# A decoder layer's cross-attention: another slot table for its side tasks, and a loop body of two batches in place of six

## The chip, the cores and the metric

One core of one Trainium2 chip. The metric is the device time of one execution in microseconds (us), median over several runs. Engines: PE (TensorE; its weight loads are listed apart as PEld), DVE (VectorE), ACT (ScalarE), POOL (GpSimd), and SP, which here only issues DMAs.

## The reference

One decoder layer for 32 batches of 100 rows of width 256: self-attention, cross-attention to a context of 1444 rows, feed-forward, each followed by a residual sum and a layer norm. The change lies in the cross-attention alone:

```python
def _L0_xattn_ref(x, cond, mask, wq, bq, wk, bk, wv, bv, wo, bo):
    q = _w8a8_linear(x, wq, bq).reshape(B, N, H, D).transpose(0, 2, 1, 3)
    k = (cond @ wk.T + bk).reshape(B, L, H, D).transpose(0, 2, 1, 3)
    v = (cond @ wv.T + bv).reshape(B, L, H, D).transpose(0, 2, 1, 3)
    scores = jnp.einsum('bhnd,bhld->bhnl', q, k) * inv_sqrt_d + mask[:, None]
    attn = jax.nn.softmax(scores, axis=-1)
    o = jnp.einsum('bhnl,bhld->bhnd', attn, v)
    o = o.transpose(0, 2, 1, 3).reshape(B, N, C)
    return _w8a8_linear(o, wo, bo)
x = _layernorm(x + _L0_xattn_ref(x, ctx_2048, mask_BxSxS2_ff0, ...), axis=-1)
```

Here B = 32, N = 100, L = 1444, C = 256, H = 16 heads of D = 16. `_w8a8_linear` rounds its input rows and the weights to 8-bit integers with a scale before it multiplies.

## The kernel before, in words

`decoder_layer` runs `self_attention`, `cross_attention` and `feed_forward` one after the other. The change touches `cross_attention` only.

**Turns and rounds.** One batch of cross-attention is one *turn*. A turn has 48 *units* (4 quads of heads times 12 tiles of 128 context rows) in rounds 0 to 47, and rounds -1, 48 and 49 around them. A unit is: PE multiplies the stacked keys `ks` by the stacked queries `qs` into the PSUM bank `unit` (L1285, four heads of 100 columns), ACT takes the exponential into `prob` (L1099) and frees the bank, and PE multiplies `prob` with the values `vaug` into `acc` (L1247), two units at a time in the odd rounds. After the last unit DVE copies `acc` to `oT` (L1438). Two `unit` banks alternate.

**Side tasks.** Everything else is a *task* that `place(u, ...)` puts behind the unit of round u. All engines walk through the same table (`slots`, in `run_turns`), each doing its own part of every task, in order. So the table is the instruction order of PE, DVE, ACT and POOL alike. The tasks of a turn b prepare batch b+1, finish batch b-1, or serve batch b itself:

- `ct` k c: PE turns a third of the context (L1211), ACT copies it to `ctxT` (L1048).
- `ka` k c and `kp` k c: the two halves of a key product on PE (L1130); at `kp` ACT writes the high part (L1057, semaphore `hi_out`) and DVE the rest (L1350), which frees the bank. `km` k c: ACT writes the middle part (L1064, `mid_out`); POOL's part of `kp` then writes the low part (L1003, `parts_out`). POOL waits for the middle part, so that `kp` of POOL runs behind `km` of ACT. There are three thirds k and two halves c, and (2, 1) is the last.
- `va` n and `vp` n: the two halves of the value products on PE (L1137); DVE adds the bias into `vaug` (L1365).
- `qq`, `qx`, `qp`, `qs`: the queries of the next batch: DVE quantises, PE turns, ACT copies, PE multiplies, DVE scales, POOL splits, PE turns, ACT copies.
- `mh` h and `ml` h: the row maximum of head h: PE computes its scores once more into `rowmax` (L1164; 1024 columns for `mh`, 420 for `ml`), and DVE adds the mask and reduces (L1391). `rowmax` is held once, so `mh` h+1 on PE waits for DVE's `mh` h. Heads 8 to 15 are of the current batch and heads 0 to 7 (rounds from `mh` 0 on) of the next one.
- `mr` g: PE turns the maxima of a quad (L1173), ACT copies them into `qs` (L1082). `ma` and `mf`: DVE reduces the mask to a flag, PE turns it; PE reads the flag at round 0 and skips the mask's product under `pe.If` (L1289) when it is zero.
- `eo`, `ex`, `ey`: the end of batch b-1: normalise, quantise, output product, residual, layer norm and store.

**The key chain.** The keys of the next batch reach `ks` by DMA, issued by SP in `stack`. When all six `hi_out` are there, SP issues four DMAs of the high part (L888), four of the middle and four of the low part for heads 0 to 7, four of the high part for heads 8 to 15, waits for the first twelve (`placed[0]`), and copies `ks` within itself by two more DMAs (L894, L896), whose landing is `stacked[0]`. The same again for heads 8 to 15 (`stacked[1]`). On PE:

```python
if kind == "mh" and h % HALF == 0:
    pe.wait_ge(stacked[h // HALF], STACKED * (b + 1))
```

so that `mh` 0 waits for `stacked[0]`. Before it, in `step`, SP loads the context of the batch after next when `ct` (2, 1) is through PE (L875).

**The loop.** `run_turns` does the preparing tasks of batch 0 alone, then turn 0, then `Fori` over 5 bodies of `BODY = 6` turns each, then turn 31. Every engine but SP runs it; SP has a loop of its own, with bodies of two turns.

Of the kernel before, what the change touches and what calls it, by code (L numbers as in the profile page):

```python
# [24 lines left out]
class Banks:  # L25
# [27 lines left out]
    def skip(self, pe, tile, turn):  # L53

        self.wait_empty(pe, tile, turn)
        pe.sem_inc(self.filled[self.bank(tile)], 1)
        pe.sem_inc(self.freed[self.bank(tile)], 1)
# [582 lines left out]
def cross_attention(nc, sems, x1, ctx_in, mask, wq, bq, wkT, bk_in, wvT, bv, wo, bo, x2):  # L640
# [8 lines left out]
    B, N, D = x1.shape  # L649
# [39 lines left out]
    UNITS = NQ * TILES  # L689
    LAG = 2  # L690
    PROBS = 4
    BODY = 6
    HALF = EARLY = H // 2
    slots = {}

    def place(u, *tasks):
        slots.setdefault(u, []).extend(tasks)
# [6 lines left out]


    place(-1, ("ct", 0, 0), ("ct", 0, 1))
    place(0, ("ct", 1, 0), ("ct", 1, 1), ("eo",), ("ma",), ("ct", 2, 0))
    place(1, ("ct", 2, 1), ("ka", 0, 0))
    place(2, ("kp", 0, 0), ("ka", 0, 1), ("ex",), ("kp", 0, 1))
    place(3, ("km", 0, 0))  # L710
    place(4, ("km", 0, 1), ("ey",), ("ka", 1, 0))
    place(5, ("kp", 1, 0), ("mh", 8))
    place(6, ("ml", 8), ("ka", 1, 1))
    place(7, ("mr", 1), ("kp", 1, 1), ("ka", 2, 0), ("km", 1, 0))
    place(8, ("mh", 9), ("kp", 2, 0), ("km", 1, 1), ("ml", 9), ("ka", 2, 1), ("kp", 2, 1), ("km", 2, 0))
    place(9, ("mh", 10), ("va", 0))
    place(10, ("qq",), ("vp", 0))
    place(11, ("km", 2, 1), ("va", 1))
    place(12, ("vp", 1), ("ml", 10))
    place(13, ("mh", 11))  # L720
    place(15, ("qx",), ("ml", 11))
    place(16, ("va", 2), ("mh", 12))
    place(17, ("vp", 2))
    place(19, ("qp",), ("ml", 12), ("mh", 13))
    place(20, ("mr", 2), ("va", 3))
    place(21, ("vp", 3), ("ml", 13), ("va", 4), ("mh", 14))
    place(22, ("vp", 4))
    place(23, ("ml", 14), ("qs", 0))
    place(24, ("mh", 15))
    place(25, ("qs", 1))  # L730
    place(26, ("ml", 15))
    place(28, ("mh", 0))
    place(30, ("ml", 0))
    place(32, ("mf",), ("mh", 1))
    place(33, ("ml", 1))
    place(35, ("mr", 3), ("mh", 2), ("ml", 2))
    place(37, ("mh", 3))
    place(40, ("ml", 3))
    place(42, ("mh", 4))
    place(43, ("ml", 4))  # L740
    place(44, ("mh", 5), ("va", 5), ("ml", 5))
    place(45, ("mh", 6))
    place(46, ("mr", 0), ("ml", 6), ("vp", 5))
    place(49, ("mh", 7), ("ml", 7))
    ROUNDS = range(-1, UNITS + LAG)
    timeline = []
    for u in ROUNDS:
# [6 lines left out]
    def batch_of(task):  # L754

        if task in end_tasks:
            return -1
        if task == ("mr", 0):
            return 1
        return 0 if task[0] in ("mr", "u") or (task[0] in ("mh", "ml") and task[1] >= EARLY) else 1  # L760
# [9 lines left out]
    with ExitStack() as ctx:  # L770
        def sb(name, shape, dt=F32):
            return ctx.enter_context(nc.sbuf_tensor("ca_" + name, shape, dt))
# [44 lines left out]
        qs = sb("qs", [FULL, 2, H, N], BF16)  # L817
# [137 lines left out]
        def run_turns(eng, do_task, do_round, skip=lambda task, turn: None):  # L955

            def turn(b, par, first=False, last=False):
                for u in ROUNDS:
                    do_round(b, par, u)
                    for task in slots.get(u, []):  # L960
                        ahead = batch_of(task)
                        if ahead == -1 and first:
                            skip(task, -1)
                        elif not (ahead == 1 and last):
                            do_task(b + ahead, (par + ahead) % 2, task)

            for task in timeline:
                if batch_of(task) == 1:
                    do_task(0, 0, task)
            turn(0, 0, first=True)  # L970
            with eng.Fori(0, (B - 2) // BODY) as body:
                for n in range(BODY):
                    turn(BODY * body + n + 1, (n + 1) % 2)
            turn(B - 1, 1, last=True)
            for n in range(EARLY):
                skip(("mh", n), B)
            for task in end_tasks:
                do_task(B - 1, 1, task)

        @block.gpsimd  # L980
        def _(pool):
# [14 lines left out]
            def do_task(b, par, task):  # L996
# [24 lines left out]
                elif task[0] == "ey":  # L1021
                    inverse_root(pool, rstd[:], var_eps[:], minus_half[:], moments_done, rstd_done, b)

            run_turns(pool, do_task, lambda b, par, u: None)

        @block.scalar
        def _(act):
# [62 lines left out]
            def do_round(b, par, u):  # L1090
# [6 lines left out]
                if u >= PROBS:  # L1097
                    act.wait_ge(pv_done, UNITS * b + u - PROBS + 1)
                act.activation(prob[0:rows(t), u % PROBS, :], unit[bank][0:rows(t), 0:QUAD * N], ACT.Exp)\  # L1099
                    .then_inc(bc.freed[bank], 1)  # L1100

            run_turns(act, do_task, do_round)

        @block.tensor
        def _(pe):
# [193 lines left out]
            def skip(task, turn):  # L1299
                bm.skip(pe, task, turn)  # L1300

            run_turns(pe, do_task, do_round, skip)


# [717 lines left out]
def decoder_layer(nc, x, context, mask, w_qkv, w_gates, w_out, xwq, xbq, xwkT, xbk, xwvT, xbv, xwo, xbo,  # L2022
                  ln1, ln2, WqT, WkT, WvT, WoT, A, Bm, WinT, WupT, WdownT, out):
    x1 = nc.dram_tensor("x1_scratch", x.shape, F32, kind="Internal").ap()
    x2 = nc.dram_tensor("x2_scratch", x.shape, F32, kind="Internal").ap()
    with ExitStack() as sems:
        self_attention(nc, sems, x, w_qkv, w_gates, w_out, x1)
        cross_attention(nc, sems, x1, context, mask, xwq, xbq, xwkT, xbk, xwvT, xbv, xwo, xbo, x2)
        feed_forward(nc, sems, x2, ln1, ln2, WqT, WkT, WvT, WoT, A, Bm, WinT, WupT, WdownT, out)
# [27 lines left out]
```

## Time and profile before

| | |
|---|---|
| median of 3 runs | 3966.52 us (3963.59 to 3967.56) |
| the profiled execution | 3963.59 us, of which the span is 3961.9 us |
| mean granted TensorE clock | 0.964 |
| PE busy / PEld busy | 92% / 66% |
| DVE / ACT / POOL busy | 66% / 43% / 16% |
| self-attention, cross-attention, feed-forward | some 950, 2250 and 760 us |

Busy shares are means over three stages with different limits. The cross-attention runs from about 982 to 3200 us; a turn in it is read from one DVE copy of `acc` (L1438) to the next. The granted clock is a share of full speed (2.4 GHz); 0.50 is the lower level of 1.2 GHz.

### The profile page before, as it was taken

The numbers are of one execution on the slowest core, as the hardware profiler recorded it, in microseconds if no ns is written. First come the engines' busy times: TensorE is split into PE (matmuls) and PEld (weight loads), VectorE is DVE, ScalarE is ACT, GpSimd is POOL, SyncE is SP. The second block draws the span as 40 slices with busy tenths as digits, with TensorE's granted clock in tenths as the row PEclk, the third lists the DMA queues.
The fourth block names the chain that finished last, engine by engine and source line by source line (L and its number), as shares of the span: only waits on it lengthen the run. The fifth ranks groups of instructions, "written<-read, shape, count | busy, mean of one in ns | idle before, by whom it ended". The sixth has DMA issues, their size and how long they took to land. (4 is left out here: it accounts for less than half of the span.)

```text
span 3961.9 us, 98144 instructions
## 1 busy us (share of the span) xinstructions
PE 3644.2 (92%) x34364; PEld 2611.9 (66%) x34364; DVE 2607.8 (66%) x6225; ACT 1696.4 (43%) x3482; POOL 653.1 (16%) x784
## 2 busy tenths in 40 slices
PE   7999999995899998999899999999999869999998
PEld 6999899985466665566556556665656546666665
DVE  4444444445587777777678777777777756656665
ACT  3222232222355555555455555555555543333332
POOL 0000000002111111111112111111111123322222
PEclk9999999997899999999999999999999979999999
DMA  3000000001655555464555545564646320000000
GB/s 98 14 13 12 4 8 12 12 9 43 115 105 104 107 98 94 98 110 97 97 106 102 105 92 105 101 109 92 112 98 108 68 60 5 13 21 12 12 12 13
DMA packets 121850, 257.28 MB, mean 65 GB/s; under 512 B 18564, under 2 KB 99276, under 8 KB 118364
## 3 DMA queue, kind: packets, MB, share of 16 engines
q1 hardware_dynamic: 113136, 243.95, 32.0%
q10 hardware_dynamic: 8300, 7.69, 0.7%
q8 instruction: 274, 4.49, 0.5%
q14 instruction: 140, 1.15, 0.1%
HBM read 99.79 MB, written 9.83 MB: 28 GB/s over the span
## 5 line engine op out<-in xcount | busy, mean ns | idle before, releaser
L1391 DVE CUSTOM_DVE_ANT_0 ca_rowmax<-ca_rowmax,ca_msk 100x1024 f32<-100x1024 f32 (+1 forms) x1024 | 924.9, 924 | 233.3 <-PE ca_rowmax L1164 227.2
L1099 ACT ACTIVATE ca_prob<-ca_unit 128x400 f32<-128x400 f32 (+1 forms) x1536 | 743.0, 501 | 723.2 <-PE ca_unit L1285 709.3
L1285 PEld LDWEIGHTS ca_unit<-ca_qs,ca_ks 99*128 99x128 bf16 (+1 forms) x6144 | 405.3, 99 | 367.1 <-issue 206.2
L1285 PE MATMUL ca_unit<-ca_qs,ca_ks 99*128 99x100 bf16 (+1 forms) x6144 | 557.4, 210 | 32.5 <-issue 18.0
L1164 PE MATMUL ca_rowmax<-ca_ks,ca_qs 96*100 96x512 bf16 (+1 forms) x1536 | 493.0, 386 | 38.7 <-DVE ca_top L1391 22.4
L1003 POOL TENSOR_TENSOR ca_key_part<-ca_key_rest,ca_key_part 128x512 bf16<-128x512 f32 (+1 forms) x192 | 215.4, 1129 | 1497.0 <-ACT ca_key_part L1064 1496.9
L1137 PE MATMUL ca_ring<-ca_wvT,ca_ctxT 128*128 128x256 f32 (+1 forms) x1536 | 424.3, 399 | 10.1 <-issue 9.2
L1247 PE MATMUL ca_acc<-ca_prob,ca_vaug 128*17 128x100 f32 x12288 | 430.4, 255 | 3.3
L1130 PE MATMUL ca_ring<-ca_ctxT,ca_wkT 128*128 128x512 f32 (+1 forms) x768 | 374.5, 589 | 0.1
L1137 PEld LDWEIGHTS ca_ring<-ca_wvT,ca_ctxT 128*128 128x128 f32 (+1 forms) x1536 | 261.6, 185 | 75.1 <-issue 35.1
L1247 PEld LDWEIGHTS ca_acc<-ca_prob,ca_vaug 128*17 128x17 f32 x12288 | 233.6, 97 | 87.6 <-issue 26.0
L1164 PEld LDWEIGHTS ca_rowmax<-ca_ks,ca_qs 96*100 96x100 bf16 x1536 | 162.2, 126 | 150.9 <-issue 75.1
L313 ACT ACTIVATE sa_capped<-sa_ps 100x400 f32<-100x400 f32 x128 | 64.5, 504 | 402.3 <-PE sa_ps L419 402.3
L1365 DVE TENSOR_TENSOR ca_vaug<-ca_ring,ca_bias_row 128x512 f32<-128x512 f32 (+2 forms) x224 | 134.0, 611 | 85.5 <-PE ca_ring L1137 85.4
L259 POOL TENSOR_SCALAR_AFFINE_SELECT sa_causal<-sa_prob 100x400 f32<-100x400 f32 x128 | 69.3, 542 | 702.0 <-ACT sa_prob L320 702.0
L516 DVE COPY sa_kT<-sa_ps 128x400 f32<-128x400 f32 x128 | 73.5, 574 | 168.4 <-PE sa_ps L88 168.4
L1350 DVE SCALAR_TENSOR_TENSOR ca_key_rest<-ca_ring,ca_bk_col,ca_key_part 128x512 f32<-128x512 f32 (+1 forms) x192 | 137.6, 716 | 69.0 <-ACT ca_key_part L1057 51.0
L1057 ACT ACTIVATE ca_key_part<-ca_ring,ca_bk_col 128x512 bf16<-128x512 f32 (+1 forms) x192 | 127.0, 661 | 120.5 <-PE ca_ring L1130 120.5
L86 PE MATMUL sa_ps<-sa_xT_hi,sa_w_hi 128*128 128x400 f32 x512 | 177.3, 346 | 0.0
L1130 PEld LDWEIGHTS ca_ring<-ca_ctxT,ca_wkT 128*128 128x128 f32 x768 | 127.3, 189 | 75.6 <-issue 34.1
L88 PE MATMUL sa_ps<-sa_xT_hi,sa_w_lo 128*128 128x400 f32 x512 | 175.0, 342 | 0.0
L87 PE MATMUL sa_ps<-sa_xT_lo,sa_w_hi 128*128 128x400 f32 x512 | 174.4, 341 | 0.0
(258 smaller groups left out, 6473.4 us busy)
## 6 DMA issues: line engine op xcount, KB each, us to landing
ca_ks<-ca_key_part SPq DMA_DIRECT2D x768, 90.2 KB, 3.9
ca_ks<-ca_ks SPq DMA_DIRECT2D x64, 722.0 KB, 5.8
ca_ctx<-in_ctx SPq DMA_DIRECT2D x32, 1408.0 KB
ca_ks<-ca_ks SPq DMA_DIRECT2D x64, 361.0 KB, 8.9
ca_msk<-in_mask_BxSxS_ff SPq DMA_DIRECT2D x32, 564.1 KB
sa_w_stage<-in_L_attn_w_qkv SPq DMA_DIRECT2D x12, 512.0 KB, 5.3
sa_x_in<-in_x ACTq DMA_DIRECT2D x8, 400.0 KB
sa_x_res<-in_x SPq DMA_DIRECT2D x8, 400.0 KB
```

The costliest lines, as they stand in the source:

```text
L86: pe.matmul(out, w_hi, x_hi, start=(start and n == 0), stop=False)
L87: pe.matmul(out, w_hi, x_lo, start=False, stop=False)
L88: last = pe.matmul(out, w_lo, x_hi, start=False, stop=(stop and n == len(pairs) - 1))
L1003: pool.tensor_tensor(key_part[:, 2, c, s], key_rest[:, n % 2, 0:w], key_part[:, 1, c, s], ALU.subtract).then_inc(parts_out, 1)
L1099: act.activation(prob[0:rows(t), u % PROBS, :], unit[bank][0:rows(t), 0:QUAD * N], ACT.Exp)\
L1130: return pe.matmul(ring[bn.bank(task)][:, 0:w], wkT_s[:, ci, c * P:(c + 1) * P], ctxT[:, ci, s], start=(ci == 0), stop=(ci == C - 1))
L1137: last = pe.matmul(ring[bn.bank(task)][0:rows(t), j * D:(j + 1) * D], ctxT[:, ci, t * TL:t * TL + rows(t)], wvT_s[:, ci, :], start=(ci == ...
L1164: last = pe.matmul(rowmax[0:N, s0:s1], qs[0:STACK, par, h, :], ks[0:STACK, par, h, s0:s1], start=True, stop=True)
L1247: last = pe.matmul(acc[32 * j:32 * j + DH + 1, g * N:(g + 1) * N], vaug[0:rows(t), par, t, head_at(g * QUAD + j), :], prob[0:rows(t), u % ...
L1285: return pe.matmul(unit[bank][0:rows(t), j * N:(j + 1) * N], ks[:, par, h, s], qs[:, par, h, :], start=(j == 0), stop=True, skip_group_che ...
L1350: dve.scalar_tensor_tensor(key_rest[:, n % 2, 0:w], ring[bank][:, 0:w], bk_col[:, c:c + 1], key_part[:, 0, c, s], ALU.add, ALU.subtract)\
L1391: dve.tensor_tensor_reduce(rowmax[0:N, s0:s1], rowmax[0:N, s0:s1], msk[:, par, s0:s1], 1.0, -3.0e38, ALU.add, ALU.max, top[:, bank, h:h + ...
```

## The change

Two edits. The slot table is written anew: the same tasks, each once, in other rounds. And the loop over the turns has a body of two turns and 15 iterations, where it had six turns and 5 iterations. Nothing else: tiles, engines, buffers and the instructions of every task are the same.

```diff
-    BODY = 6
...
-    place(0, ("ct", 1, 0), ("ct", 1, 1), ("eo",), ("ma",), ("ct", 2, 0))
-    place(1, ("ct", 2, 1), ("ka", 0, 0))
-    place(2, ("kp", 0, 0), ("ka", 0, 1), ("ex",), ("kp", 0, 1))
-    place(3, ("km", 0, 0))
-    place(4, ("km", 0, 1), ("ey",), ("ka", 1, 0))
-    place(5, ("kp", 1, 0), ("mh", 8))
-    place(6, ("ml", 8), ("ka", 1, 1))
-    place(7, ("mr", 1), ("kp", 1, 1), ("ka", 2, 0), ("km", 1, 0))
-    place(8, ("mh", 9), ("kp", 2, 0), ("km", 1, 1), ("ml", 9), ("ka", 2, 1), ("kp", 2, 1), ("km", 2, 0))
-    place(9, ("mh", 10), ("va", 0))
-    place(10, ("qq",), ("vp", 0))
-    place(11, ("km", 2, 1), ("va", 1))
-    place(12, ("vp", 1), ("ml", 10))
-    place(13, ("mh", 11))
-    place(15, ("qx",), ("ml", 11))
-    place(16, ("va", 2), ("mh", 12))
-    place(17, ("vp", 2))
-    place(19, ("qp",), ("ml", 12), ("mh", 13))
-    place(20, ("mr", 2), ("va", 3))
-    place(21, ("vp", 3), ("ml", 13), ("va", 4), ("mh", 14))
-    place(22, ("vp", 4))
-    place(23, ("ml", 14), ("qs", 0))
-    place(24, ("mh", 15))
+    place(1, ("eo",), ("ka", 0, 0), ("kp", 0, 0))
+    place(3, ("km", 0, 0), ("ct", 1, 0), ("ex",))
+    place(4, ("ka", 0, 1), ("kp", 0, 1), ("ey",))
+    place(5, ("ct", 1, 1))
+    place(6, ("km", 0, 1))
+    place(7, ("ka", 1, 0), ("kp", 1, 0), ("mh", 8))
+    place(8, ("km", 1, 0))
+    place(9, ("ml", 8), ("ka", 1, 1), ("kp", 1, 1), ("mr", 1))
+    place(10, ("mh", 9), ("km", 1, 1), ("ct", 2, 0))
+    place(11, ("ct", 2, 1), ("mh", 10))
+    place(12, ("ml", 9), ("ka", 2, 0), ("kp", 2, 0))
+    place(13, ("qq",), ("ml", 10), ("mh", 11))
+    place(14, ("ka", 2, 1), ("kp", 2, 1))
+    place(15, ("ml", 11))
+    place(16, ("km", 2, 0), ("km", 2, 1), ("mh", 12))
+    place(17, ("qx",), ("ml", 12), ("qp",))
+    place(18, ("mh", 13), ("va", 0), ("vp", 0))
+    place(19, ("ml", 13))
+    place(20, ("mh", 14))
+    place(21, ("ml", 14), ("va", 1), ("mr", 2), ("vp", 1))
+    place(23, ("mh", 15), ("qs", 0))
+    place(24, ("va", 2), ("ml", 15), ("vp", 2))
     place(25, ("qs", 1))
-    place(26, ("ml", 15))
-    place(28, ("mh", 0))
-    place(30, ("ml", 0))
-    place(32, ("mf",), ("mh", 1))
-    place(33, ("ml", 1))
-    place(35, ("mr", 3), ("mh", 2), ("ml", 2))
-    place(37, ("mh", 3))
-    place(40, ("ml", 3))
-    place(42, ("mh", 4))
-    place(43, ("ml", 4))
-    place(44, ("mh", 5), ("va", 5), ("ml", 5))
+    place(27, ("mh", 0))
+    place(28, ("va", 3))
+    place(29, ("ml", 0), ("mh", 1), ("vp", 3))
+    place(31, ("ml", 1), ("mh", 2))
+    place(33, ("ml", 2), ("va", 4))
+    place(34, ("mr", 3), ("mh", 3), ("vp", 4))
+    place(36, ("ml", 3))
+    place(37, ("mh", 4), ("va", 5), ("vp", 5))
+    place(38, ("ma",))
+    place(39, ("ml", 4))
+    place(41, ("mh", 5))
+    place(43, ("ml", 5))
+    place(44, ("mf",))
     place(45, ("mh", 6))
-    place(46, ("mr", 0), ("ml", 6), ("vp", 5))
-    place(49, ("mh", 7), ("ml", 7))
+    place(47, ("ml", 6))
+    place(49, ("mr", 0), ("mh", 7), ("ml", 7))
...
-            with eng.Fori(0, (B - 2) // BODY) as body:
-                for n in range(BODY):
-                    turn(BODY * body + n + 1, (n + 1) % 2)
+            with eng.Fori(0, B // 2 - 1) as pair:
+                turn(2 * pair + 1, 1)
+                turn(2 * pair + 2, 0)
```

## Rows read from the trace of the kernel before

**Rows 1.** The page, busy time by engine (share of the span, instructions).

```profile
PE 3644.2 (92%) x34364; PEld 2611.9 (66%) x34364; DVE 2607.8 (66%) x6225; ACT 1696.4 (43%) x3482; POOL 653.1 (16%) x784
```

**Rows 2.** Busy time by windows: one ordinary turn, then each body's first turn.

```profile
core 0: us, PE busy (x) PEld busy (x) DVE busy (x) ACT busy (x) POOL busy (x), PEclk, DMA share, GB/s
1240.68:1305.91 65.23, 63.35 (x766) 40.80 (x766) 52.07 (x124) 36.61 (x74) 10.06 (x11) 1.00 0.57 106
...
1507.43:1581.99 74.56, 65.71 (x766) 43.02 (x766) 52.06 (x124) 36.83 (x74) 10.06 (x11) 0.93 0.51 94
...
1925.21:2001.24 76.03, 66.03 (x766) 43.24 (x766) 52.06 (x123) 36.97 (x74) 10.07 (x11) 0.93 0.51 93
...
2334.43:2408.35 73.92, 65.37 (x766) 42.77 (x766) 52.06 (x123) 36.83 (x74) 10.06 (x11) 0.95 0.51 95
...
2746.12:2818.71 72.59, 64.64 (x766) 42.03 (x766) 52.06 (x123) 36.72 (x74) 10.07 (x11) 0.95 0.53 97
```

**Rows 3.** PE's waits, 1100 to 3150 us: total us, times, longest.

```profile
PE ca_ring L1211 <- issue: 26.7, 4, 7.8
...
PE ca_unit L1285 <- issue: 17.3, 25, 3.5
...
PE ca_ring L1137 <- issue: 9.2, 5, 2.1
```

**Rows 4.** Timeline of DVE: the copies that end turn 0 and turn 30.

```profile
1105.48 0.57 DVE L1438 COPY ca_oT<-ca_acc 128x400 f32<-128x400 f32 x1 [0.50 <-PE ca_acc L1247]
...
3150.25 0.57 DVE L1438 COPY ca_oT<-ca_acc 128x400 f32<-128x400 f32 x1 [0.57 <-PE ca_acc L1247]
```

**Rows 5.** DMA queues in one turn, 1240.7 to 1305.9 us.

```profile
q8 instruction: 7, 0.11, 0.8%
```

**Rows 6.** All DMA queues in one loop turn of self-attention, 370 to 484 us.

```profile
q1 hardware_dynamic: 820, 0.82, 2.6%
q10 hardware_dynamic: 410, 0.41, 1.1%
```

**Rows 7.** Busy time by windows, one whole loop turn of self-attention.

```profile
597.86:712.21 114.35, 112.17 (x746) 103.34 (x745) 53.96 (x146) 33.25 (x70) 9.68 (x17) 0.99 0.04 11
```

**Rows 8.** Timeline of PE, one ordinary turn (start us, us, operation).

```profile
1305.78 0.82 PE L1164 MATMUL ca_rowmax<-ca_ks,ca_qs 96*100 96x512 bf16 x3
...
1324.47 1.57 PE L1130 MATMUL ca_ring<-ca_ctxT,ca_wkT 128*128 128x420 f32 x4
1325.88 0.35 PE L1285 MATMUL ca_unit<-ca_qs,ca_ks 99*128 99x100 bf16 x4
1326.15 0.54 PE L1247 MATMUL ca_acc<-ca_prob,ca_vaug 128*17 128x100 f32 x16
1326.62 0.63 PE L1164 MATMUL ca_rowmax<-ca_ks,ca_qs 96*100 96x512 bf16 x2
1327.09 1.03 PE L1137 MATMUL ca_ring<-ca_wvT,ca_ctxT 128*128 128x256 f32 x4
1327.96 0.35 PE L1285 MATMUL ca_unit<-ca_qs,ca_ks 99*128 99x100 bf16 x4
...
1351.10 0.63 PE L1164 MATMUL ca_rowmax<-ca_ks,ca_qs 96*100 96x512 bf16 x2
...
1371.83 0.82 PE L1164 MATMUL ca_rowmax<-ca_ks,ca_qs 96*100 96x512 bf16 x3
```

**Rows 9.** Timeline of PE ahead of turn 0: the key products and `mh` 0.

```profile
988.34 10.56 PE L1130 MATMUL ca_ring<-ca_ctxT,ca_wkT 128*128 128x512 f32 x24
...
1022.03 1.41 PE L1164 MATMUL ca_rowmax<-ca_ks,ca_qs 96*100 96x512 bf16 x3 [9.97 <-DMA ca_ks<-ca_ks]
```

**Rows 10.** Timeline of SP in the same turn as rows 8.

```profile
1326.90 12.17 SPq L888 DMA_DIRECT2D ca_ks<-ca_key_part  x16
...
1340.94 0.59 SPq L896 DMA_DIRECT2D ca_ks<-ca_ks  x1
```

**Rows 11.** The page, DMA issues: KB each, median us from issue to landing.

```profile
ca_ks<-ca_ks SPq DMA_DIRECT2D x64, 361.0 KB, 8.9
```

**Rows 12.** Busy time by windows, behind a PE wait of 3.48 us that ended at 1433.75.

```profile
1435.00:1438.00 3.00, 3.00 (x25) 1.64 (x25) 1.64 (x4) 0.51 (x1) 0.00 (x0) 0.50 0.00 0
```

## The prediction

> **What bounds the kernel now.** First the page's busy times: PE is at 92%, no other engine above 66% [rows 1]. Then the windows, one turn each: in an ordinary turn of 65.2 us PE is busy 63.35 us, DVE 52.1, ACT 36.6, POOL 10 [rows 2]. So the turn is PE's, with some 1.9 us of waits, and the table can give back no more than that: 31 x 1.9 = 59 us over the turns that prepare a next batch. Third, PE's waits over the turns. What the reader is to see is that the long ones name no engine: "issue" ahead of L1211 four times, 26.7 us in all, and smaller ones ahead of L1285 and L1137 [rows 3]. L1211 is the first thing in a turn, and four is the number of times that a loop of five bodies jumps back. Those four turns last 74.56, 76.03, 73.92 and 72.59 us [rows 2], on average 74.3: 9.1 us above an ordinary one. Of this 26.7/4 = 6.7 us is the wait, the rest is mostly clock: the granted clock of these turns is 0.93 to 0.95 and PE is busy 1.3 to 2.7 us longer for the same 766 matmuls [rows 2]. After a wait of 3.48 us elsewhere the clock stood at 0.50, the 1.2 GHz level, in the three microseconds from 1435 on [rows 12]. A wait of PE costs more than its length.
>
> From the end of turn 0 to that of turn 30 are 2044.8 us [rows 4]. Thirty turns at 65.2 are 1956, four jumps 36; some 52 us are left for the other issue waits and what they do to the clock.
>
> **The loop.** Bodies of two turns: 15 iterations, 14 jumps back in place of 4. The instructions between are the same. Is a jump as dear when the body is a third as long? The nearest rows on either side: in a turn PE's instruction queue brings 7 packets, 0.11 MB [rows 5], so it reads its program from memory as it runs. In self-attention, a loop with one turn of 746 matmuls and 745 weight loads [rows 7], the queues in a turn are only q1 and q10 [rows 6]: no instruction is fetched, and no issue wait stands at its jump. A body that is held is free; one that is streamed costs 9.1 us a jump. Two turns are 2 x 766 matmuls and as many weight loads, 3064 against 1491, and 14 packets. I take it as streamed: 10 x 9.1 = 91 us more (10 x 7.4 = 74 by the shortest of the four, 10 x 10.8 = 108 by the longest). No cover hides it, since PE is the bound and jumps at a turn's start.
>
> The Trainium skill ("Runtime: NRT & Kernel Launch", Instruction fetch mechanics) says that PE's instruction memory is 128 KiB, a FIFO of 16 KiB blocks, and that a taken branch out of the blocks held forces a fetch before execution goes on. By that page 14 blocks don't fit in 8 and the 91 us stand; it speaks for unrolling, against this change. The trace agrees as far as it goes: 7 packets of 0.11 MB are 16 KB each, and the held loop fetches none.
>
> The waits inside the body (52 us above) stand at fixed places in the code. Other code puts them elsewhere: none to twice as many, -52 to +52 us; I take no change.
>
> **The table, on PE.** Work is only reordered, so its sum stays. What moves is the distance between the last key product and `mh` 0, and between them lies a chain that PE waits for at its end: ACT's high part, 16 DMAs of SP, the wait for the first twelve, two copies inside `ks`, their landing. In the turn shown SP begins at 1326.90, 1.0 us after the last key product (PE's next row starts at 1325.88), issues the sixteen in 12.2 us, issues the second copy at 1340.94, and such a copy lands after 8.9 us: 1349.8 [rows 8, 10, 11]. PE comes to `mh` 0 at 1351.10, 25.2 us after the key product [rows 8]. The chain needs 1349.8 - 1325.9 = 24.0 us, so it is hidden with a microsecond to spare. Ahead of turn 0 it is bare: key products end at 998.9, `mh` 0 starts at 1022.03 after a wait of 9.97 us for the DMA: 23.1 us [rows 9]. Bounds 23.1 and 25.2 (later and PE would have waited in the trace); I take 24.0.
>
> Before, the last key product is in round 8 and `mh` 0 in round 28. After, rounds 14 and 27. PE's work between, by differences of starts in rows 8 (unit 0.27, pair of `prob` products 0.47, `mh` 0.47, half of a value task 0.87; `ml` by its columns 0.19, an estimate): 13 units 3.5, 7 pairs 3.3, four `mh` 1.9, five `ml` 1.0, six value halves 5.2, and `qx`, `qp`, `mr` 2 and two `qs`, some 1.4 together: 16.3 us, with small waits 17. So PE stands at `mh` 0 for 24 - 17 = 7 us in each of the 31 turns that prepare a next batch. The four value halves that used to stand ahead of `mh` 0 (3.5 us) now stand behind it.
>
> The turn is then the sum of three stretches:
> - Turn's start to last key product: 20.1 us before (1305.78 to 1325.88) [rows 8]. Added ahead of it are six units, three pairs, `mh` 10 and 11, `ml` 10 and `mr` 0: 1.6 + 1.4 + 0.9 + 0.2 + 0.3 = 4.4, so 24.5. DVE's order has `kp` (1, 0) behind the long `ey`, and ACT's `km` (1, 0) waits for it, so I add 1 us: 25.5 (24.5 to 27).
> - The chain: 24.0.
> - `mh` 0 to the turn's end: 20.7 before (1351.10 to 1371.83) [rows 8], in which 19 units, 11 pairs, six `mh`, seven `ml`, two value halves, `mf`, `mr` 3 and `mr` 0 are only some 17 us of work. Added are a unit and four value halves, 3.7, less `mr` 0, 0.3: 20.7 if all of it fills waits, 24.1 if none. DVE has `vp` 3 and 4 and `ma` more in it. I take 22.3.
>
> Sum 71.8, against 66.05 for the same three stretches now [rows 8]: 5.8 us. A stall of 7 us lowers the clock as the jump does: 1.3 to 2.7 us by rows 2, partly in DVE's shadow; I take 1.7. So 7.5 us a turn (2.4 to 12), 31 x 7.5 = 232 us. The wait before `mh` 0 takes in whatever delay falls between key product and `mh` 0.
>
> **Moves that cost nothing.** `ct` (2, 1) goes from round 1 to 11, so the context load starts just ahead of the key DMAs; its slack until the next turn is over 30 us; should its tail delay them it is in the 24 to 25.2. SP's later steps (second half, `x_q`, store, residual, mask) start some 5 us later in a longer turn; `stacked[1]`, needed by `mh` 8, has 10 us to spare. `ma` and `mf` go to rounds 38 and 44 and are wanted at round 0. `qx`, `ml` 12, `qp` in one round let PE wait for ACT's copy, but ahead of `mh` 0, where it is free. Ahead of turn 0 the keys come slower, `kp` and `ct` alternating in two banks: 3 us once.
>
> **Sum.** On the profiled execution's own time, 3963.6 us: + 91 + 232 + 3 = 4290. The median of the runs is 3 us above it, which is nothing here. 0.2% (8 us) is about what a measurement of this kernel can tell from no change.
>
> **Rivals.**
> - *The chain stays hidden*: if SP's sixteen issues go faster, or the rounds between are longer than their work. Then only the loop is left: 3963.6 + 91 = 4055. For it: the chain has 1 us of slack now, and DMA times are medians. Against it: the bare chain is 23.1 us and 17 us of work stand against it. Chance 0.12.
> - *The short body is held* (other side): PE keeps two turns as it keeps the self-attention loop [rows 6, 7]. Then all jumps are free (-36) and no fetch is left inside (-52): 3876 with the chain hidden, 4110 with the stall. It decides from some body size between 1491 and 4 x 766 instructions. Against it: 7 packets a turn, so 14 would have to fit. Chance 0.03 for faster, 0.03 for 4110.
> - *DVE becomes the bound behind `mh` 0*: eight row maxima, three value tasks, `ma`, and the clock: each turn 3 to 5 us more than in my sum, 4410 or more. DVE is busy 52 us of 65 now, and most of what it has left comes late. Chance 0.10.
> - *Everything cancels*: under 0.01.
>
> The forecast itself, jumps and stall, has 0.71; its own range is 4160 to 4400, by 4 to 11 us a turn. The range given, 4110 to 4400, takes in the stall with a held loop and leaves out the first rival and half of the third. Faster 0.03, same 0.01, slower 0.96.
>
> **What would show it.** PE waits "issue" ahead of L1211 fourteen times, 5.8 to 7.8 us each; a wait of PE or its weight load for DMA `ks` ahead of L1164, about 30 times, 5 to 9 us; turns of 71 to 74 us, and 9 more in every second; granted clock about 0.93 over the stage; the end of `kp` at some 25 us of a turn. Wrong it would be if SP's sixteen issues took less than 8 us, if L1211 had fewer waits or far shorter ones, or if `mh` 0 came without a wait because PE was late itself.

## The result and the profile after

The changed kernel takes 4216.0 us (median of 4 runs, 4209.7 to 4229.5) against 3965.8 before: ratio 1.0636, 95% interval 1.0607 to 1.0664, some 250 us more. Forecast were 4290 (4110 to 4400).

The page of the kernel after, its span, busy times and PE's instruction queue:

```profile
span 4215.3 us, 98197 instructions
...
PE 3754.6 (89%) x34364; PEld 2681.6 (64%) x34364; DVE 2581.6 (61%) x6225; ACT 1680.9 (40%) x3482; POOL 646.0 (15%) x784
...
q8 instruction: 297, 4.87, 0.5%
```

PE does the same 34364 matmuls [rows 1] and is busy 110 us longer with them, so a good part of the loss is clock; its mean fell from 0.964 to 0.936. Where the rest is, PE's waits say (kernel after, 1100 to 3420 us; total us, times, longest):

```profile
PE ca_ring L1211 <- issue: 87.4, 28, 3.9
PE ca_rowmax L1164 <- DVE ca_top L1391: 72.1, 61, 2.0
PE ca_rowmax L1164 <- DMA ca_ks<-ca_ks: 69.9, 30, 3.1
...
PE ca_unit L1285 <- issue: 0.4, 2, 0.3
```

Against [rows 3]: the wait at a turn's start is now there 28 times, which is 14 jumps with two waits each (6.2 us a jump; 6.7 before). A wait for the key copies is new, once in a turn. And the issue waits inside the body, 17.3 us ahead of L1285 and 9.2 ahead of L1137 before, are gone.

The turns by windows (kernel after, same columns as [rows 2]); turns 3 and 5 begin with a jump, turn 4 doesn't:

```profile
1263.26:1345.18 81.92, 69.62 (x769) 45.01 (x765) 51.42 (x124) 36.12 (x74) 9.83 (x11) 0.90 0.47 85
1345.18:1417.58 72.40, 66.79 (x769) 42.69 (x765) 51.13 (x124) 36.03 (x74) 9.82 (x11) 0.95 0.53 96
1417.58:1498.98 81.40, 69.39 (x769) 44.70 (x765) 51.44 (x126) 36.12 (x74) 9.83 (x11) 0.90 0.47 86
```

From the end of turn 0 to the end of turn 30 (DVE's copies, to be held against [rows 4]):

```profile
1116.62 0.57 DVE L1438 COPY ca_oT<-ca_acc 128x400 f32<-128x400 f32 x1
...
3404.24 0.57 DVE L1438 COPY ca_oT<-ca_acc 128x400 f32<-128x400 f32 x1
```

2287.6 us in place of 2044.8: 242.8 of the 253.4 us between the spans. The 14 turns behind a jump last 80.5 us on average, the 15 second turns 72.6. The end of turn 0 is later by 11.1 us; 1.4 of these stand ahead of batch 0's `mh` 0 (1023.41 in place of 1022.03), the rest behind it.

PE over these thirty turns, before and after (columns as in [rows 2]):

```profile
1105.48:3150.25 2044.77, 1930.43 (x22951) 1238.91 (x22951) 1563.70 (x3690) 1097.41 (x2220) 302.00 (x330) 0.98 0.55 101
```

```profile
1116.62:3404.24 2287.62, 2039.41 (x22954) 1307.76 (x22950) 1537.40 (x3691) 1082.82 (x2220) 294.75 (x330) 0.93 0.50 91
```

Of the 242.8 us, 109.0 are PE being busy longer with the same matmuls, at a granted clock of 0.93 in place of 0.98, and 133.9 are PE standing idle.

Turn 4 on PE (kernel after, timeline), the counterpart of [rows 8]:

```profile
1345.26 0.82 PE L1164 MATMUL ca_rowmax<-ca_ks,ca_qs 96*100 96x512 bf16 x3
...
1368.70 1.64 PE L1130 MATMUL ca_ring<-ca_ctxT,ca_wkT 128*128 128x420 f32 x4
1370.17 0.35 PE L1285 MATMUL ca_unit<-ca_qs,ca_ks 99*128 99x100 bf16 x4
...
1372.10 0.63 PE L1164 MATMUL ca_rowmax<-ca_ks,ca_qs 96*100 96x512 bf16 x2 [0.50 <-DVE ca_top L1391]
...
1376.65 0.64 PE L1164 MATMUL ca_rowmax<-ca_ks,ca_qs 96*100 96x512 bf16 x2 [1.83 <-DVE ca_top L1391]
1377.12 3.16 PE L1137 MATMUL ca_ring<-ca_wvT,ca_ctxT 128*128 128x256 f32 x8
...
1393.90 0.63 PE L1164 MATMUL ca_rowmax<-ca_ks,ca_qs 96*100 96x512 bf16 x2 [2.43 <-DMA ca_ks<-ca_ks]
...
1417.66 0.82 PE L1164 MATMUL ca_rowmax<-ca_ks,ca_qs 96*100 96x512 bf16 x3
```

and SP in it (compare [rows 10]):

```profile
1371.19 10.57 SPq L888 DMA_DIRECT2D ca_ks<-ca_key_part  x16
...
1384.44 0.59 SPq L896 DMA_DIRECT2D ca_ks<-ca_ks  x1
```

The same turn by its three stretches, and three microseconds behind the 1.83 us wait (columns as in [rows 2]):

```profile
1345.26:1370.17 24.91, 24.44 (x232) 14.49 (x231) 17.64 (x48) 16.25 (x33) 5.13 (x5) 1.00 0.25 76
1370.17:1393.90 23.73, 18.69 (x226) 12.97 (x225) 16.03 (x39) 9.89 (x20) 4.70 (x6) 0.93 0.87 132
1393.90:1417.39 23.49, 23.38 (x306) 15.06 (x306) 17.19 (x38) 9.89 (x21) 0.00 (x0) 0.93 0.49 82
...
1377.00:1380.00 3.00, 3.00 (x10) 2.27 (x9) 2.11 (x6) 0.00 (x0) 1.64 (x3) 0.60 0.85 114
```

What to see: the stretches (turn's start to last key product, from there to `mh` 0, and from `mh` 0 to the turn's end) are 24.9, 23.7 and 23.5 us. In the middle one PE is busy 18.7 of 23.7 us, part of that at the low clock: eight value matmuls take 3.0 us from 1377.12 on, where four take 0.87 at full clock [rows 8].

### The profile page after: what moved, and what is told of

It reads as the page before. It is cut to its first block and busy times, and to the rows that moved or that the text cites. A ratio compares the mean times of both kernels' runs of the same rounds, so it can differ in the third digit from the quotient of the medians.

```text
span 4215.3 us, 98197 instructions
## 1 busy us (share of the span) xinstructions
PE 3754.6 (89%) x34364; PEld 2681.6 (64%) x34364; DVE 2581.6 (61%) x6225; ACT 1680.9 (40%) x3482; POOL 646.0 (15%) x784
## 5 line engine op out<-in xcount | busy, mean ns | idle before, releaser
L1099 ACT ACTIVATE ca_prob<-ca_unit 128x400 f32<-128x400 f32 (+1 forms) x1536 | 733.0, 500 | 801.7 <-PE ca_unit L1285 794.9
L1164 PE MATMUL ca_rowmax<-ca_ks,ca_qs 96*100 96x512 bf16 (+1 forms) x1536 | 512.2, 403 | 164.2 <-DVE ca_top L1391 82.1
L1285 PEld LDWEIGHTS ca_unit<-ca_qs,ca_ks 99*128 99x128 bf16 (+1 forms) x6144 | 399.9, 101 | 252.4 <-issue 144.7
L1285 PE MATMUL ca_unit<-ca_qs,ca_ks 99*128 99x100 bf16 (+1 forms) x6144 | 539.8, 214 | 6.1 <-issue 0.4
L1137 PE MATMUL ca_ring<-ca_wvT,ca_ctxT 128*128 128x256 f32 (+1 forms) x1536 | 467.7, 440 | 0.4 <-DVE ca_vaug L1365 0.4
L1247 PE MATMUL ca_acc<-ca_prob,ca_vaug 128*17 128x100 f32 x12288 | 439.4, 257 | 0.2
L1137 PEld LDWEIGHTS ca_ring<-ca_wvT,ca_ctxT 128*128 128x128 f32 (+1 forms) x1536 | 318.3, 215 | 80.3 <-issue 17.3
L1130 PE MATMUL ca_ring<-ca_ctxT,ca_wkT 128*128 128x512 f32 (+1 forms) x768 | 362.8, 596 | 3.8 <-DVE ca_key_rest L1350 2.0
L1247 PEld LDWEIGHTS ca_acc<-ca_prob,ca_vaug 128*17 128x17 f32 x12288 | 235.0, 97 | 90.4 <-issue 29.2
L1211 PE MATMUL ca_ring<-ca_ident,ca_ctx 128*128 128x128 f32 (+1 forms) x768 | 138.0, 304 | 90.5 <-issue 87.4
L1130 PEld LDWEIGHTS ca_ring<-ca_ctxT,ca_wkT 128*128 128x128 f32 x768 | 138.7, 197 | 101.2 <-issue 88.4
L1211 PEld LDWEIGHTS ca_ring<-ca_ident,ca_ctx 128*128 128x128 f32 (+1 forms) x768 | 98.1, 153 | 136.6 <-issue 124.6
L516 DVE COPY sa_kT<-sa_ps 128x400 f32<-128x400 f32 x128 | 73.5, 574 | 168.3 <-PE sa_ps L88 168.3
```

Source lines behind the costliest of these rows:

```text
L1130: return pe.matmul(ring[bn.bank(task)][:, 0:w], wkT_s[:, ci, c * P:(c + 1) * P], ctxT[:, ci, s], start=(ci == 0), stop=(ci == C - 1))
L1137: last = pe.matmul(ring[bn.bank(task)][0:rows(t), j * D:(j + 1) * D], ctxT[:, ci, t * TL:t * TL + rows(t)], wvT_s[:, ci, :], start=(ci == ...
L1164: last = pe.matmul(rowmax[0:N, s0:s1], qs[0:STACK, par, h, :], ks[0:STACK, par, h, s0:s1], start=True, stop=True)
L1211: last = pe.transpose(tile[:, n * TL:n * TL + rows(t)], ctx_t[0:rows(t), t, c * P:(c + 1) * P], ident[0:rows(t), 0:rows(t)])
L1247: last = pe.matmul(acc[32 * j:32 * j + DH + 1, g * N:(g + 1) * N], vaug[0:rows(t), par, t, head_at(g * QUAD + j), :], prob[0:rows(t), u % ...
L1285: return pe.matmul(unit[bank][0:rows(t), j * N:(j + 1) * N], ks[:, par, h, s], qs[:, par, h, :], start=(j == 0), stop=True, skip_group_che ...
```

## Experiments

Every ratio is against the kernel before on the same chip. Its medians there were 3973.3 and 3975.0 us, some 8 us above the first ones, so ratios are compared, and microseconds of difference are the ratio's times 3966. The interval of a ratio is some 11 to 17 us either way, and of a difference between two kernels' ratios some 20 us.

### e1: the loop alone

```diff
-    BODY = 6
+    BODY = 2
```

> The table of before with a body of two turns, nothing else. Theory 1: a jump costs PE some 8 us wherever it stands, and the issue waits inside the body (52 us in before, with their clock) belong to long straight stretches of code, so they go: 10 x 8 - 52 = +28 us, 3995 us; PE's waits show issue ahead of L1211 14 times and none of 2 us ahead of L1285 or L1137. Theory 2: the waits inside the body depend on the table and not on the body's length: +80 to +91 us, 4045 to 4055 us. Theory 3: a short body is held: no issue wait ahead of L1211, 3880 us.

Measured: 4042.2 us, ratio 1.0177 (1.0146 to 1.0208), +70 us. PE's waits, 1100 to 3270 us:

```profile
PE ca_ring L1211 <- issue: 83.9, 14, 7.1
...
PE ca_ring L1137 <- issue: 22.3, 13, 2.7
```

Fourteen jumps at 6.0 us of wait (83.9/14); the first turns last 73.3 us on average (14 of them), 8.1 above the ordinary 65.2. Theory 3, the held body, is refuted. So is the second half of theory 1: the wait inside the body does not vanish with a short body. It stands at one place, a value task late in the second turn, in 13 bodies of 15. The result is nearest to theory 2: +70 us lies 10 below its +80 to +91, and 42 above theory 1's +28. Ten jumps are worth 70 us, 7 each, net.

### e2: the table alone

```diff
-            with eng.Fori(0, B // 2 - 1) as pair:
-                turn(2 * pair + 1, 1)
-                turn(2 * pair + 2, 0)
+            with eng.Fori(0, (B - 2) // 6) as body:
+                for n in range(6):
+                    turn(6 * body + n + 1, (n + 1) % 2)
```

(against the kernel after.)

> The table of after with the body of six turns of before. Theory 1: turns of 72.5 us remain, 10 jumps go (-80), issue waits inside the body come back at about two per body (+50): 4185 us. Theory 2: the table has no issue waits inside: -80 us against after, 4136 us. If the two edits hang together otherwise (the stall at mh 0 only with the short body): near 3970 us. The wait for the DMA ahead of L1164 should be there 30 times at 2 to 2.5 us.

Measured: 4143.1 us, ratio 1.0427 (1.0395 to 1.0460), +169 us. PE's waits over the turns:

```profile
PE ca_rowmax L1164 <- DMA ca_ks<-ca_ks: 77.6, 30, 4.2
PE ca_rowmax L1164 <- DVE ca_top L1391: 75.4, 64, 2.1
PE ca_ring L1211 <- issue: 25.7, 8, 4.0
...
PE ca_unit L1285 <- issue: 2.5, 6, 1.1
```

Theory 2 again: it had -80 us against the kernel after, and -83 were measured. The wait at `mh` 0 is there with either body and so is the table's alone; four jumps cost 25.7 us of wait as in [rows 3]; and with this table even a body of six turns has no issue wait over 1.1 us inside. Between e1 and e2 those waits go with the table, not with the length. The two edits add up: 70 + 169 = 239 us for the two edits one by one, 252 together, each with an interval of some 12 us either way.

### e3 and e4: longer bodies, the table of before

```diff
-    BODY = 6
+    BODY = 10
```

> The table of before with a body of ten turns: two jumps in place of four. Two jumps less: -16 us. Theory 1: issue waits inside come about every third turn of straight code, nine or ten as before: 3950 us. Theory 2: they stand at two places per body, six in all: -36 us, 3930 us.

Measured: 3950.9 us, ratio 0.9951 (0.9934 to 0.9969), -19 us, as theory 1 had it (-16; theory 2 had -36).

```diff
-    BODY = 6
+    BODY = 30
```

> The table of before with all thirty turns in one body: no jump back. Four jumps less: -32 to -36 us. Theory 1: issue waits inside stay at one in three turns: 3930 us. Theory 2: they stand at two places per body, so two in all: -75 us, 3890 us. Rival: the longer program costs something of its own (launch, fetching), then it is not below 3960 us.

Measured: 3903.3 us, ratio 0.9824 (0.9790 to 0.9859), -70 us: the fastest kernel of the study, faster than both. PE over thirty turns, and its waits in e4 from 1106 to 2100 us, and from 2400 to 3090 us:

```profile
1106.44:3090.09 1983.65, 1897.47 (x22951) 1229.68 (x22951) 1562.04 (x3690) 1090.30 (x2220) 301.91 (x330) 0.99 0.56 104
```

```profile
PE ca_unit L1285 <- issue: 1.0, 6, 0.2
```

```profile
PE ca_unit L1285 <- issue: 18.9, 21, 4.8
PE ca_acc L1247 <- issue: 10.8, 5, 4.4
```

With no jump, the first 18 turns last 64.4 to 65.3 us each, with no issue wait worth the name, and the twelve behind them 64.7 to 71.9. The -70 us are near theory 2's -75, but by luck: its two waits are not what the trace shows, and neither theory had this picture. Nor are there fewer waits inside: over the thirty turns the issue waits other than those ahead of L1211 sum to 34.4 us here and to 29.3 before. Against the thirty turns of before, 61.1 us are gone: 28.2 of them are PE's idle time, which is about the 26.7 of the four jumps' waits, and 33.0 are PE being less long busy with the same 22951 matmuls, at a granted clock of 0.99 in place of 0.98. This agrees with a jump's costing clock as well as time. Why PE waits for instructions late in a straight run and not early was not tried: it stays open.

### e5 and e7: work moved into the wait

Against the kernel after; e5:

```diff
-    place(27, ("mh", 0))
-    place(28, ("va", 3))
-    place(29, ("ml", 0), ("mh", 1), ("vp", 3))
+    place(27, ("va", 3), ("vp", 3), ("mh", 0))
+    place(29, ("ml", 0), ("mh", 1))
```

> After, with one value task (va 3, vp 3, 1.7 us of PE) moved from behind mh 0 to just ahead of it. Theory 1 (PE stands at mh 0 for the key chain, 2.3 us a turn): the task fills the wait, mh 0 starts when it did, and each of 31 turns is 1.7 us shorter, with some clock: 4216 - 54 to -85 = 4130 to 4160 us, wait for the DMA about 0.6 us each. Rival (the stretch behind mh 0 is DVE's, or the wait at mh 0 is only what another wait left over): no change, 4216 us.

Measured: 4175.9 us, ratio 1.0509 (1.0468 to 1.0550), 0.0127 below the kernel after, or -50 us (expected -54 to -85; rival 0). e7 moves the next value task too:

```diff
+    place(26, ("va", 3), ("vp", 3))
-    place(27, ("mh", 0))
-    place(28, ("va", 3))
-    place(29, ("ml", 0), ("mh", 1), ("vp", 3))
+    place(27, ("va", 4), ("vp", 4), ("mh", 0))
+    place(29, ("ml", 0), ("mh", 1))
...
-    place(33, ("ml", 2), ("va", 4))
-    place(34, ("mr", 3), ("mh", 3), ("vp", 4))
+    place(33, ("ml", 2))
+    place(34, ("mr", 3), ("mh", 3))
```

> After, with two value tasks (3.5 us of PE) ahead of mh 0. Theory 1: the wait for the DMA is gone and mh 0 starts about 1.2 us later than in after; net 2.3 us a turn, and more by the clock that no longer falls: -71 to -120 us, 4100 to 4145 us. Rival: no change.

Measured: 4162.0 us, ratio 1.0464 (1.0422 to 1.0506), -68 us against the kernel after (expected -71 to -120; rival 0). PE's waits over the turns, e5 (its lines stand one lower) and e7:

```profile
PE ca_rowmax L1163 <- DVE ca_top L1390: 91.6, 112, 2.0
...
PE ca_rowmax L1163 <- DMA ca_ks<-ca_ks: 26.8, 28, 2.9
```

```profile
PE ca_rowmax L1164 <- DVE ca_top L1391: 98.0, 127, 2.0
...
PE ca_rowmax L1164 <- DMA ca_ks<-ca_ks: 0.9, 2, 0.5
```

The wait for the DMA falls from 69.9 to 26.8 us and, in e7, to 0.9. PE's waits for DVE grow from 72 to 92 and 98 us: with the value tasks gone from behind `mh` 0, there is less for PE to do between two row maxima. Both gains lie 3 to 4 us short of their expected ranges, which is less than the interval; the rival is excluded.

What is left in e7 matters more. Thirty turns of e1, the old table in the same body, and of e7:

```profile
1100.35:3230.72 2130.37, 1960.68 (x22951) 1261.43 (x22951) 1563.39 (x3690) 1101.01 (x2220) 302.03 (x330) 0.95 0.53 97
```

```profile
1125.01:3349.68 2224.67, 2005.89 (x22954) 1273.77 (x22950) 1544.05 (x3691) 1081.48 (x2220) 294.82 (x330) 0.95 0.51 93
```

The table's part of the loss in these thirty turns is 2287.6 - 2130.4 = 157 us, half of it PE's idle time (78.5) and half longer busy time (78.7). With the wait for the key copies gone, 63 us come back, and 94 stay: e7's second turns still last 70.0 us on average, against 72.6 and the ordinary 65.2. PE's waits for DVE at the row maxima are 98 us there and were 16.9 in the turns of e1. So the key chain is one part of the table's price; the rest goes with those waits and the clock, and no experiment took them away.

### e6: a wait ahead of a longer one

Against the kernel after:

```diff
-    place(18, ("mh", 13), ("va", 0), ("vp", 0))
+    place(18, ("va", 0), ("vp", 0), ("mh", 13))
```

> After, with mh 13 behind va 0 and vp 0 in round 18 in place of ahead of them, so that PE doesn't wait 1.8 to 2.0 us for DVE's mh 12 there. Theory 1: the key chain is under way by then and ends when it did, so the time saved there is waited at mh 0 (4.2 us in place of 2.3): 4216 us, +-10. Rival (every wait of PE in the turn counts): -1.8 x 31 = -56 us, 4160 us.

Measured: 4232.5 us, ratio 1.0640 (1.0599 to 1.0681); the kernel after has 1.0636. No change within the interval, as theory 1 had it, and the rival's -56 us are excluded. The wait moved, it did not go (PE's waits, e6):

```profile
PE ca_rowmax L1164 <- DMA ca_ks<-ca_ks: 98.7, 30, 5.2
...
PE ca_rowmax L1164 <- DVE ca_top L1391: 58.4, 75, 1.4
```

14 us less for DVE, 29 us more for the DMA: 3.3 us each time, where 4.2 were expected. Between the last key product and `mh` 0, this wait of PE costs nothing.

### e8: a longer chain

Against the kernel after:

```diff
-                put(1, (0,))
-                repeat(0)
-                put(1, (1, 2))
+                put(1, (0, 1, 2))
+                repeat(0)
```

> After, with the copies for heads 0 to 7 issued behind the eight remaining key DMAs, some 10.5 us later; nothing else. Theory 1: the chain is that much longer and PE's wait at mh 0 grows from 2.3 to about 12.5 us: +10 us in 31 turns, 4500 to 4540 us. Rival (the chain is not what PE waits for, or SP's issues overlap with it): +0 to 100 us.

Measured: 4405.0 us, ratio 1.1077 (1.1035 to 1.1120), 0.0441 above the kernel after: +175 us, 5.6 us a turn, between the two theories. SP and PE in one turn of e8, and PE's waits:

```profile
1397.51 15.63 SPq L888 DMA_DIRECT2D ca_ks<-ca_key_part  x24
...
1413.90 0.59 SPq L896 DMA_DIRECT2D ca_ks<-ca_ks  x1
```

```profile
1426.16 1.09 PE L1163 MATMUL ca_rowmax<-ca_ks,ca_qs 96*100 96x512 bf16 x2 [8.36 <-DMA ca_ks<-ca_ks]
```

```profile
PE ca_rowmax L1163 <- DMA ca_ks<-ca_ks: 219.1, 28, 8.7
```

The mechanism was right and the size was off. The eight DMAs did not bring their 10.6 us along: 24 in a row take 15.6 us, since the issues among them that used to run beside the copies no longer do, and SP goes on to the copies 0.2 us behind them, where it waited 2.1 us for the first twelve in the kernel after. In the turn shown `mh` 0 starts 29.7 us behind the last key product (PE's next row starts at 1396.49), in place of 23.7. Of these 5.9 us, 3.1 are the later issue of the second copy, and 2.8 are that it takes longer to land, 12.3 us from its issue to `mh` 0 in place of 9.5; the expectation had no term for the landing. The wait at `mh` 0 is 219.1/28 = 7.8 us in place of 2.3, 5.5 more, and the turn is 5.6 longer: nearly one for one.

## Why the prediction was right

**What bounds the kernel.** Held. PE is the bound, and the loss is waits of PE (133.9 us of 242.8) and clock (109.0). Only in the stretch ahead of `mh` 0 is it the key chain that PE waits for.

**The loop, +91 us.** Mechanism and count right: 14 jumps with 6.2 us of issue wait, no cover. Price 9.1 us taken from four turns; over 14 turns it is 80.5 - 72.6 = 7.9 us in the kernel after and 8.1 in e1. So ten more are 79, not 91. That a body of two turns is streamed (the page's packets grew from 274 to 297) held. The Trainium skill ("Runtime: NRT & Kernel Launch", Instruction fetch mechanics) says that a taken branch whose target is not in the current window of two pages forces a fetch of the target before execution goes on. The 14 waits agree. Self-attention's loop doesn't: its 1491 matmuls and weight loads [rows 7] are more than the 512 instructions of two such blocks of 256, by the same section, and it fetches nothing [rows 6]. The measurement decides: what PE holds here is more than two of these blocks, as the prediction took it.

**The issue waits inside the body, 0 (-52 to +52 us).** This is the term that missed. It measured about -52: no wait over 0.3 us is left, and thirty turns with fourteen jumps add up to the time measured without such a term. The prediction had the bound and chose the middle. e1 and e2 show which edit it was: they stay with the old table in a short body and are all but gone with the new table in a long one. That PE merely stands still more often now, so that its instructions catch up, is a rival that e7 doesn't quite exclude: with hardly a wait for the key copies left, 7.1 us of issue waits are back (4.1 in three waits ahead of L1247, 3.0 in eleven ahead of L1285). Why the new table has so few was not tried.

**The three stretches.** 25.5, 24.0 and 22.3 + 1.7 of clock were forecast for a turn without jump; 24.9, 23.7 and 23.5 were measured, 72.1 against 73.5. In the middle stretch the turn follows the chain, as e8 shows by adding to it and e5 and e7 by filling the wait, and e6 shows that a wait of PE ahead of `mh` 0 doesn't count. The clock's share was larger than the 1.7 us taken: PE is busy 66.8 us in the turn in place of 63.35, some 3.4 us more, part of it hidden in the middle stretch.

**The wait at `mh` 0, 7 us.** Mis-sized: 2.3 us. The chain's length was right; it was PE that came later, 21.3 us behind the last key product in place of 17. PE's work in between was 18.7 us in place of the 16.3 summed, and its other waits 2.6 in place of 0.7. DVE has the row maxima of heads 11 to 13, `qp` and the last key parts within four rounds: PE waits 0.5 and 1.8 us there, and the second of these takes the clock to 0.60 over three microseconds. It cost nothing, because of what the prediction said: what falls between key product and `mh` 0 is taken in.

**The table in all**, 232 + 3 us forecast: e2 has 169. Add back the 52 of the issue waits: 221. That it comes so near is in part luck: a wait of 7 us was forecast and 2.3 measured, and what made up for it are PE's other waits and the clock, which e7 still has.

**The sum.** Over 30 turns: 30 x 7.4 + (14 x 7.9 - 4 x 9.1) - 52 = 244; measured 242.8. Of the 74 us between forecast and result, 52 are the waits inside the body, 12 to 17 the jumps, the rest the turn.

**Rivals.** The hidden chain: refuted by 30 waits for it, and by e8. The held body: refuted, see e1. DVE as the bound behind `mh` 0: in that stretch DVE is busy 17.2 of 23.5 us and PE 23.4; refuted for this kernel. PE's waits for DVE at the row maxima did grow (72 us, in the turns of e1 16.9), though not to the price that this rival names.

## What to carry to other kernels

Where the bounding engine walks through a hand-written order, look for chains that leave it (ACT, DMA issues, a landing) and come back to it: the chain's length hardly depends on the order of that engine's own work (24.0 us before, 23.7 after), so the distance between its two ends in that work decides, and what is missing is waited each time. Fill such a wait with work from behind it, and don't polish small waits in front of it; then look at what the filling has taken away elsewhere, for here 50 and 68 us came back of the 182 that the table costs in this body (252 - 70). And count a loop's jumps as work of the bounding engine: here 8 us each, and the same code in one body without a jump was worth 1.8% with nothing else changed.

## What the runs showed of the hardware

DVE's addition in `ey` (L1428) took three times as long before as after, in 30 of its 32 executions. The line's own row (times in ns: least, median, most), kernel before and kernel after:

```profile
L1428 DVE TENSOR_TENSOR ca_summed<-ca_summed,ca_bias_row x32: 424/1221/1223, 1116.2 to 3203.2; 100x256 f32<-100x256 f32 x32
```

```profile
L1428 DVE TENSOR_TENSOR ca_summed<-ca_summed,ca_bias_row x32: 424/425/426, 1127.9 to 3458.2; 100x256 f32<-100x256 f32 x32
```

Before, it starts at 1316.61 in the turn of [rows 8], and POOL is busy from 1316.39:

```profile
1316.61 1.22 DVE L1428 TENSOR_TENSOR ca_summed<-ca_summed,ca_bias_row 100x256 f32<-100x256 f32 x1
```

```profile
1316.39 2.46 POOL L1003 TENSOR_TENSOR ca_key_part<-ca_key_rest,ca_key_part 128x512 bf16<-128x512 f32 x2 [38.00 <-ACT ca_key_part L1064]
```

After, POOL's key part starts only when it is done. But the slowing has moved, not gone. Once a turn POOL's last key parts now meet two short operations of DVE (kernel after, the turn shown above); elsewhere in the turn L1400 takes 0.16 us and L1401 0.17 to 0.18, and before neither ever took over 0.18:

```profile
1372.74 1.92 POOL L1003 TENSOR_TENSOR ca_key_part<-ca_key_rest,ca_key_part 128x420 bf16<-128x420 f32 x2 [7.49 <-ACT ca_key_part L1064]
```

```profile
1373.16 0.59 DVE L1400 TENSOR_TENSOR ca_top<-ca_top 100x4 f32<-100x4 f32 x1
1373.78 0.92 DVE L1401 TENSOR_SCALAR ca_top_part<-ca_top 100x4 bf16<-100x4 f32 x1
```

So DVE was slowed beside an engine with which it shares nothing in the program; POOL itself hardly was (1.23 us a key part of 512 columns beside DVE, 1.16 alone). The Trainium skill ("Advanced Engine Details and Errata", GPSIMD Details) says that POOL shares a read and a write interface with DVE, in conflict with DVE instructions that have two SBUF inputs or run in a 2-port perf mode. The rows of L1428 and L1400, which read two SBUF operands, agree with it; L1401 reads one, and whether it ran in such a mode no row shows. No kernel here tried the overlap by itself. The new table gave DVE back some 1.6 us a turn (two additions, 1.2 to 0.43 us each) and took some 1.2 of them again, and neither bought nor cost anything that shows, as DVE is not the bound.

Behind a wait of PE the granted clock was lower: 0.60 in the three microseconds behind the wait of 1.83 us, where it was 1.00 in the three before, and 0.90 on average in the turn behind a jump.
